# Spectral mixing with three Gauss forms summed apart, and two-bank VectorE products

## The edit

The forms are no longer combined on the 8 chunks. TensorE sums all three forms with one product of 384 columns per chunk, of 32-column weights, into the group of 32 partitions c % 4. ScalarE copies the 384 columns out in one operation, and GpSimd forms p0 - p2, p0 + p1 and p2 - p0 once per column pair. VectorE multiplies two chunks with one operation that reads two neighbouring PSUM banks (768 elements). The replication works on pairs of chunks, two pairs ahead; the mixing of a pair of chunks follows each replication. The row products write 64 partitions each, twice as many as before. The negated attention (ATN) is not made any more. PSUM is one tensor of eight banks in the program, with the same banks underneath.

```diff
@@ DMA issues: the counts of rep_psum and bx_ready are per pair of chunks (4 for a column pair, 8 before)
@@ GpSimd
+                gp.wait_ge(S["skip_used"], 8 * (L + 1))
                 for kp in range(KP_COUNT[L]):
-                    nk = 2 if kp < NKP - 1 else 1
-                    for c in range(8):
-                        k = (KP_BASE[L] + kp) * 8 + c
-                        form = lambda f: at(BX + 384 * (k % NBX) + KY * f, [[3 * KY, nk], [1, KY]])
-                        gp.wait_ge(S["bx_ready"], k + 1)
-                        nc.gpsimd.tensor_tensor(form(1), form(0), form(1), add).then_inc(S["comb_ready"], 1)
+                    kk = KP_BASE[L] + kp
+                    cols = 2 if kp < NKP - 1 else 1
+                    form = lambda f: at(AS + 384 * (kk % 2) + KY * f, [[3 * KY, cols], [1, KY]])
+                    mode = lambda f: at(YR + 384 * kp + KY * f, [[3 * KY, cols], [1, KY]])
+                    gp.wait_ge(S["acc_used"], kk + 1)
+                    nc.gpsimd.tensor_tensor(mode(0), form(0), form(2), sub)
+                    nc.gpsimd.tensor_tensor(mode(1), form(0), form(1), add)
+                    nc.gpsimd.tensor_tensor(mode(2), form(2), form(0), sub).then_inc(S["modes_made"], 1)
@@ ScalarE
-                    act.wait_ge(S["bx_used"], 2 * (kk + 1))
-                    if kp == 0:
-
-                        act.wait_ge(S["skip_used"], 8 * (L + 1))
-                    for f, part, scale in ((0, 1, 1.0), (1, 0, 1.0), (2, 1, -1.0)):
-                        last = nc.scalar.activation(at(YR + 384 * kp + 64 * f, [[192, cols], [1, 64]]),
-                                                    pat(3 + 3 * (kk % 2), 64 * cols * part, [[64, cols], [1, 64]]), ACT.Copy, scale=scale)
-                    last.then_inc(S["acc_used"], 1)
+                    act.wait_ge(S["bx_used"], 4 * (kk + 1))
+                    if kk >= 2:
+                        act.wait_ge(S["modes_made"], kk - 1)
+                    n = 3 * KY * cols
+                    nc.scalar.activation(sb[:, AS + 384 * (kk % 2):AS + 384 * (kk % 2) + n], bank[6 + kk % 2][:, 0:n], ACT.Copy).then_inc(S["acc_used"], 1)
@@ TensorE
-                pe.wait_ge(S["attn_ready"], L + 1)
...
-                REP = (0, 1, 2, 7)
-
-                def rep(m):
-
-                    kp = m // 2
+
+                def rep(i):
+
+                    kp, pair = divmod(i, 4)
                     nk = 2 if kp < NKP - 1 else 1
...
-                    for r in range(4):
-                        if m >= 1:
-
-                            pe.wait_ge(S["bx_ready"], 8 * KP_BASE[L] + 4 * m - 3 + r)
-                        c = 4 * (m % 2) + r
-                        mm(bank[REP[r]][:, 0:3 * KY * nk], sb[0:96, SEL:SEL + 512].bitcast(bf16)[:, 128 * c:128 * c + 128], moving, start=True, stop=True).then_inc(S["rep_psum"], 1)
+                    if i >= 2:
+                        pe.wait_ge(S["bx_ready"], 4 * KP_BASE[L] + i - 1)
+                    for r in range(2):
+                        c = 2 * pair + r
+                        last = mm(bank[2 * (i % 2) + r][:, 0:3 * KY * nk], sb[0:96, SEL:SEL + 512].bitcast(bf16)[:, 128 * c:128 * c + 128], moving, start=True, stop=True)
+                    last.then_inc(S["rep_psum"], 1)
 
                 def to_rows(kp):
 
                     kk = KP_BASE[L] + kp
-                    pe.wait_ge(S["acc_used"], kk + 1)
+                    pe.wait_ge(S["modes_made"], kk + 1)
...
                     for half in range(2):
                         for j in range(cols):
-                            o = YR + 192 * (2 * kp + j) + 64 * half
-                            last = mm(bank[4 + kk % 2][:, 64 * half + 32 * j:64 * half + 32 * j + 32], sb[:, o:o + 128], cst(C_STK, 32), start=True, stop=True)
+                            for part in range(2):
+                                o, c = YR + 192 * (2 * kp + j) + 64 * (half + part), 64 * half + 32 * j
+                                last = mm(bank[4 + kk % 2][64 * part:64 * part + 64, c:c + 32], sb[:, o:o + 64], cst(C_STK, 32), start=True, stop=True)
                     last.then_inc(S["sy_psum"], 1)
 
+                pairs = 4 * KP_COUNT[L]
                 rep(0)
-                for m in range(2 * KP_COUNT[L]):
...
-                    if m + 1 < 2 * KP_COUNT[L]:
-                        rep(m + 1)
-                    if second and kp:
+                rep(1)
+                for i in range(pairs):
+                    kp, pair = divmod(i, 4)
                     kk = KP_BASE[L] + kp
+                    n = 3 * KY * (2 if kp < NKP - 1 else 1)
+                    pe.wait_ge(S["bx_ready"], 4 * KP_BASE[L] + i + 1)
+                    if i + 2 < pairs:
+                        rep(i + 2)
+                    if pair == 0 and kk >= 2:
+                        pe.wait_ge(S["acc_used"], kk - 1)
+                    for r in range(2):
+                        c = 2 * pair + r
+                        o = BX + 384 * c
+                        last = mm(bank[6 + kk % 2][32 * (c % 4):32 * (c % 4) + 32, 0:n], sb[:, ATP + 32 * c:ATP + 32 * c + 32], sb[:, o:o + n],
+                                  start=c < 4, stop=c >= 4, skip_group_check=True)
+                    last.then_inc(S["bx_used"], 1)
+                    if pair == 2 and kp:
                         to_rows(kp - 1)
-                    if not second and kk >= 2:
-                        pe.wait_ge(S["acc_used"], kk - 1)
-
-                    pe.wait_ge(S["comb_ready"], 8 * KP_BASE[L] + 4 * m + 4)
-                    for part, at_, f in ((0, ATP, 1), (1, ATP, 0), (1, ATN, 2)):
-                        for r in range(4):
-                            c = 4 * second + r
-                            k = 8 * kk + c
-                            last = mm(bank[3 + 3 * (kk % 2)][32 * r:32 * r + 32, n * part:n * part + n], sb[:, at_ + 32 * c:at_ + 32 * c + 32],
-                                      at(BX + 384 * (k % NBX) + KY * f, [[3 * KY, nk], [1, KY]]), start=not second and f == 1, stop=second == 1 and f != 0, skip_group_check=True)
-                    last.then_inc(S["bx_used"], 1)
@@ VectorE
-                v.tensor_scalar(sb[:, ATN:ATN + 256], sb[:, ATP:ATP + 256], -1.0, None, mult).then_inc(S["attn_ready"], 1)
...
-                    for c in range(8):
-                        k = kk * 8 + c
+                    for pair in range(4):
+                        k = kk * 4 + pair
                         dve.wait_ge(S["rep_psum"], k + 1)
-                        if k >= NBX:
-
-                            dve.wait_ge(S["bx_used"], k // 4 - 1)
-                        o = BX + 384 * (k % NBX)
-                        x = XC + 384 * (kk % 3)
-                        v.tensor_tensor(sb[:, o:o + n], bank[(0, 1, 2, 7)[c % 4]][:, 0:n], sb[:, x:x + n], mult).then_inc(S["bx_ready"], 1)
+                        if k >= 4:
+
+                            dve.wait_ge(S["bx_used"], k - 3)
+                        v.tensor_tensor(at(BX + 768 * pair, [[384, 2], [1, n]]), pat(2 * (pair % 2), 0, [[512, 2], [1, n]]),
+                                        at(XC + 384 * (kk % 3), [[0, 2], [1, n]]), mult).then_inc(S["bx_ready"], 1)
```

More of the change, by code:

```diff
@@ L165, in at_part, with __init__, __getitem__ @@
             return bass.AP(tensor=t, offset=off, ap=[[t.shape[1], n]] + [list(d) for d in dims])
-        bank = [ctx.enter_context(nc.psum_tensor(f"bank{i}", [128, 512], f32)) for i in range(8)]
+        psum = ctx.enter_context(nc.psum_tensor("bank", [128, 8 * 512], f32))
+        class Bank:
+            def __init__(self, i):
+                self.first = 512 * i
+            def __getitem__(self, key):
+                rows, cols = key
+                lo, hi = cols.start or 0, 512 if cols.stop is None else cols.stop
+                return psum[rows, self.first + lo:self.first + hi]
+        bank = [Bank(i) for i in range(8)]
         scratch_xn = nc.dram_tensor("scratch_xn", [NI, H, W], f32)
@@ L178, in pat @@
         def pat(bk, off, dims, lo=0, hi=128):
-            return bass.AP(tensor=bank[bk], offset=off + lo * 512, ap=[[512, hi - lo]] + [list(d) for d in dims])
+            return bass.AP(tensor=psum, offset=512 * bk + off + lo * 4096, ap=[[4096, hi - lo]] + [list(d) for d in dims])
         NPIX = NI * W
@@ L211, in build @@
         AF, BP = U, U + 3 * NA
-        ATP, ATN, SSA = (BP + 3168 + 256 * i for i in range(3))
+        ATP, SSA = BP + 3168, BP + 3168 + 512
         MT = SSA + 256
@@ L231, in build @@
         TG = FF
-        assert XC + 3 * 384 <= SB and ZC + 1024 <= XT and BX + NBX * 384 <= XC and 2 * KU * 128 <= NPIX
+        AS = BX + NBX * 384
+        assert XC + 3 * 384 <= SB and ZC + 1024 <= XT and AS + 2 * 384 <= XC and 2 * KU * 128 <= NPIX
         HH = GG
@@ L298, in build @@
             zeroed t_ready z_ready z_pool_ready z_used gout_psum exp_in exp_ready
-            mixT_in mixT_psum mixT_ready attn_ready xt_loaded
```

(29 more changed lines are left out.)

## The computation

```python
out = jnp.einsum('bhts,bhsd->bhtd', attn_w, vs)
...
def _spec_conv(x, w, out_hw):
    xf = jnp.fft.rfft2(x, norm='forward')
    top = jnp.einsum('bimn,iomn->bomn', xf[:, :, :m1, :m2], wc[0])
    bot = jnp.einsum('bimn,iomn->bomn', xf[:, :, -m1:, :m2], wc[1])
```

## Baseline

| what | before |
|---|---|
| median of 3 runs | 881.79 us (875.65 to 885.18) |
| profiled execution | 876.46 us |
| span of its slowest core (core 5) | 874.7 us |
| TensorE busy in the span | 666.1 us, 76% |
| VectorE busy | 566.4 us, 65% |
| GpSimd busy | 332.9 us, 38% |
| ScalarE busy | 246.9 us, 28% |
| granted TensorE clock, mean of core 5 | 0.858 |

### One profiled run, no edit

One profiled execution on the slowest core, in us unless ns is written; L12 is line 12 of the kernel. 1 busy time (PEld: TensorE's weight loads), 2 busy tenths in 40 slices (PEclk: granted clock), 3 DMA queues, 4 the chain that ended last, 5 costly groups with the idle time before them and its releaser, 6 DMA issues.

```text
span 874.7 us, 20131 instructions; the slowest of 8 cores (867.0 to 874.7 us)
## 1 busy us (share of the span) xinstructions
PE 666.1 (76%) x8068; PEld 497.2 (57%) x8068; DVE 566.4 (65%) x1583; ACT 246.9 (28%) x601; POOL 332.9 (38%) x486
## 2 busy tenths in 40 slices
PE   0597599989998528949999998961259977488896
PEld 0573466679887417527666987751113322267894
DVE  3877488847659788876987477896822322644552
ACT  0311112223575623110222347652022211041110
POOL 3657168825634575443887165543000000100000
PEclk9888699989798557988999899955598989699998
DMA  7763111120000007330111000000599996068501
GB/s 178 194 78 75 46 29 46 48 85 1 2 1 2 0 20 140 58 88 20 48 47 27 4 4 4 4 11 0 105 240 187 202 204 121 1 131 166 109 11 32
DMA packets 113966, 60.58 MB, mean 69 GB/s; under 512 B 60934, under 2 KB 104561, under 8 KB 113745
## 3 DMA queue, kind: packets, MB, share of 16 engines
q1 hardware_dynamic: 113874, 59.30, 33.6%
HBM read 47.59 MB, written 8.72 MB: 64 GB/s over the span
## 4 chain that ended last, share of the span: by engine, by line
PE 52%; DVE 20%; SPq 8%; ACT 6%; POOL 5%; DMA 5%; issue 3%; DVEq 0%; ACTq 0%
PE bank L1137 6%; PE bank L1104 5%; PE bank L1326 4%; PE bank L1344 3%; PE bank L1082 3%; PE bank L1207 3%; PE bank L1116 3%; SPq L513 3%; DMA x_tiles<-scratch_x 2%; PE bank L1166 2%; DVE low_columns L395 2%; PE bank L1175 2%; PE bank L1064 2%; PE bank L1249 2%; DVE low_columns L434 2%
## 5 line engine op out<-in xcount | busy, mean ns | idle before, releaser
L764 POOL TENSOR_TENSOR columns<-columns 128x128 f32<-128x128 f32 (+1 forms) x264 | 118.8, 451 | 67.7 <-DVE columns L1503 65.5
L1503 DVE TENSOR_TENSOR columns<-bank,columns 128x384 f32<-128x384 f32 (+1 forms) x264 | 124.3, 541 | 14.7 <-PE bank L1104 14.6
L657 POOL TENSOR_TENSOR columns<-columns 128x132 f32<-128x132 f32 (+4 forms) x70 | 51.5, 735 | 117.0 <-DVE columns L1553 90.4
L776 POOL TENSOR_TENSOR low_columns<-low_columns 128x8 f32<-128x8 f32 (+1 forms) x32 | 64.0, 2005 | 14.9 <-DVE low_columns L368 13.1
L339 PE MATMUL bank<-low_columns 128*128 128x8 f32 (+2 forms) x72 | 15.1, 330 | 68.7 <-DVE low_columns L395 55.1
L1104 PE MATMUL bank<-columns,low_columns 96*128 96x384 bf16 (+1 forms) x264 | 61.8, 332 | 6.0 <-DVE columns L1503 1.8
L1249 PE MATMUL bank<-x_tiles,columns 128*128 128x512 f32 x64 | 37.8, 746 | 36.3 <-DMA x_tiles<-scratch_x 36.3
L813 POOL MEMSET columns<- 128x4160 f32 x1 | 3.6, 3564 | 149.0 <-DVE low_columns L1729 149.0
L1137 PE MATMUL bank<-columns 128*32 128x128 f32 (+1 forms) x1584 | 57.2, 278 | 1.1 <-POOL columns L764 1.1
L1718 DVE SCALAR_TENSOR_TENSOR columns<-bank,columns 128x512 f32<-128x512 f32 x32 | 19.9, 682 | 55.2 <-ACT columns L948 55.2
L919 ACT ACTIVATE columns<-bank,low_columns 128x128 f32<-128x128 f32 x128 | 48.1, 455 | 25.7 <-PE bank L1220 17.8
(11 more groups left out here) (214 smaller groups left out, 1487.6 us busy)
## 6 DMA issues: line engine op xcount, KB each, us to landing
x_tiles<-scratch_x SPq DMA_DIRECT2D x32, 268.0 KB, 7.7
columns<-in_w3r SPq DMA_DIRECT2D x14, 520.0 KB, 9.1
columns<-in_w3i SPq DMA_DIRECT2D x14, 520.0 KB, 10.3
columns<-scratch_xb SPq DMA_DIRECT2D x32, 192.0 KB
scratch_xn<-columns SPq DMA_DIRECT2D x8, 512.0 KB, 4.1
columns<-scratch_xn SPq DMA_DIRECT2D x8, 512.0 KB, 10.8
x_tiles<-scratch_x SPq DMA_DIRECT2D x32, 67.0 KB, 5.7
low_columns<-in_x SPq DMA_DIRECT2D x4, 512.0 KB, 7.8
```

The source lines that it names most:

```text
L657: link(nc.gpsimd.tensor_tensor(o, a, b_, op), gp, "pool")
L764: nc.gpsimd.tensor_tensor(form(1), form(0), form(1), add).then_inc(S["comb_ready"], 1)
L776: nc.gpsimd.tensor_tensor(r, r, at(ROOT, [[0, n]]), ALU.pow).then_inc(S["rstd_ready"], 1)
L1503: v.tensor_tensor(sb[:, o:o + n], bank[(0, 1, 2, 7)[c % 4]][:, 0:n], sb[:, x:x + n], mult).then_inc(S["bx_ready"], 1)
```

## Timing with the edit

Slower: a run takes 4.5% more time than it did.

The changed kernel takes 919.94 us (median, 913.49 the fastest) where the kernel before takes 878.72 us (875.17 to 885.18) in the same comparison: ratio 1.0449, 95% interval 1.0392 to 1.0506, slower.

A forecast was written before the change was run, and what follows sets the result against it. TensorE and VectorE were both taken as close to the bound, with TensorE's work growing: 4 x (0.40 + 0.68) + 0.95 = about 5.3 us against 4.26, 33 times, +34 us, giving 916 us, range 892 to 938.

The forecast's parts named there:

- TensorE is as tight as VectorE in the loop before: Both layers' column-pair loops before the change: TensorE nearly gapless, both engines close to the bound, one pair taking 4.26 us.
- A replication of two chunks takes 0.40 us: TensorE in the changed loop: each of four replications per column pair was put at 0.40 us.
- A mixing block of two chunks takes 0.68 us: TensorE in the changed loop: four blocks per column pair, two groups filled, 0.68 us each, at least 0.64 us streaming.
- The row products stay near 0.95 us: TensorE, once per column pair: row products put at 0.95 us, against 0.91 us before the change.
- Four VectorE products of about 0.88 us, 3.5 us: VectorE per column pair: eight products of 3.81 us in all become four of roughly 0.88 us, 3.5 us.
- The last column pair of each layer: Each layer's end: ScalarE, three GpSimd operations, then row products, perhaps 1 us more; the dropped negated copy saves less.
- The time of 916 us: Whole kernel: 916 us expected, +34 us from 33 column pairs; slower by over 1% given a chance of 0.78.
- The other side: Mixing blocks overlap to about 0.4 us, VectorE bounds the loop at 3.6 us, kernel 861 us; over 1% faster: 0.12.

## Review

### Why the prediction was right

The forecast was 916 us; 919.94 us was measured. The main cause is what was forecast: **a mixing block now fills two of the four 32-column groups of the array, so each column pair has four blocks, each as deep as one of the two before**. A mixing block is the mixing products that TensorE issues between two replications; its depth is the number of columns that stream through its fullest group, 384 columns of two records each in both kernels. In the changed kernel a block of four records takes 0.78 us from its start to the start of the next work, and the four take 3.11 us where two blocks took 1.59 us.

The runs isolate it. With the same products issued four chunks at a time, a block of eight records, two in each group, also took 0.78 us, and the kernel 873.18 us, 0.9941 of the kernel before. With both chunks of a pair in one group, and still four blocks a column pair, a block took 1.41 us and the kernel 997.71 us. So a pair of chunks costs 1.41 us in one group, 0.78 us in two and half of 0.78 us in four. Of the 1.55 us a column pair between two groups and four, about 0.3 us is two blocks fewer at 0.14 us each beyond their depth, and the rest is depth.

Point by point:

- *TensorE is as tight as VectorE in the loop before, so a dearer mixing lengthens it directly.* Right in the main. When only the groups of the kernel before were halved, its two blocks grew by 1.33 us together, its column pair by 0.98 us, and the kernel went to 907.82 us (ratio 1.0351): the rest was time in which VectorE had paced the second replication.
- *A replication of two chunks takes 0.40 us.* 0.42 us.
- *A mixing block of two chunks takes 0.68 us, at least 0.64 us for two records of 384 columns.* 0.78 us. The floor was right: with one group instead of two a block grew by 1.41 - 0.78 = 0.63 us. But I gave the block 0.04 us on top of it and it has 0.14 us, nearly the 0.15 us that the blocks before had (0.79 us). Four blocks make 0.4 us of it.
- *The row products stay near 0.95 us.* 0.59 us. I carried the old block over, though their shape changed: 16 records with 64-column weights instead of 8 with 128-column weights. That the column pair was summed to 5.27 us and measured at 5.38 us is luck: this miss of 0.36 us cancels the 0.4 us of the mixing blocks.
- *Four VectorE products of about 0.88 us, 3.5 us.* In the changed kernel each takes 0.96 us, standing alone with a wait ahead of each; back to back, with four chunks mixed at a time, four took 3.60 us. It did not matter: with single-bank products put back the kernel took 919.15 us, and a pair of chunks took 1.20 us either way.
- *The last column pair of each layer now ends through ScalarE, three GpSimd operations and the row products, perhaps 1 us more.* From the start of the last full mixing block of layer 0 to the last row store it is 2.71 us before (182.26 to 184.97) and 3.49 us after (201.02 to 204.51), 0.8 us.
- *The time of 916 us.* It was 34 us added to a first median of 881.79 us, which is 3.9%. The kernel before then measured 878.72 us beside the changed one, and the ratio was 1.0449. So the growth was forecast somewhat too small, and the base, 3 us high, hid a part of that.
- *The other side: blocks of about 0.4 us, VectorE the bound, 861 us.* It did not come: a block beside a replication took 0.78 us from start to start. Filling four groups brings 0.39 us for each pair of chunks and a column pair of 3.86 us that VectorE bounds, but that is another kernel, and it came to 873.18 us.

The Trainium skill, TensorEngine Tiling (Array Packing), section Tiling Modes, says that tiles of the array load weights and multiply in parallel, and that a switch of the tiling mode drains TensorE. The first agrees with 0.78 us for four records in two groups and for eight in four. For the second, the start-to-start time that a block has over its depth, 0.13 to 0.15 us before, after and with one group, fits a drain ahead of the 128-column products; no run took the switch away, so it is not shown. The same page, section Theoretical Speedup, gives up to four times for a dimension of at most 32; here 1.41 us in one group against 0.39 us in four is 3.6 times.

### What to carry to other kernels

When small products are packed side by side into the array, a block costs the depth of its fullest group: count groups filled per block, not instructions or total columns. A finer software pipeline (pairs of chunks here instead of fours) can halve the packing without changing a single product, and the loop that freed VectorE and GpSimd then gets slower. Hold back the packed products until a block fills all groups, and let the other engines' steps stay finer. A shorter instruction on one engine is worth nothing in a loop whose step another engine sets, and shows up as the wait ahead of it.

### What the runs showed that was not expected

- Row products with 64-column weights into two halves of the array were cheaper than half as many with 128-column weights: 16 records in 0.59 us against 8 records in 0.91 us. Splitting them looked like an added cost. Their weight loads span 0.55 and 0.97 us, nearly the whole block in both, so the loads may set it; no run tested that.
- The granted clock falls for some 4 us at the entry of some loops and not of others. It stands at 1.00 in the middle of the loops, in the dense changed one as in the one before. Windows of three traces at the loops' first column pair (window in us, its length, then busy time and count of PE, PEld, DVE, ACT and POOL, granted clock, DMA share, GB/s). The kernel before, two windows of layer 0's loop and two of layer 1's:

```profile
113.00:117.00 4.00, 2.73 (x12) 1.23 (x11) 3.20 (x7) 0.00 (x0) 1.78 (x4) 1.00 0.00 0
117.00:121.00 4.00, 3.53 (x63) 1.96 (x67) 4.00 (x9) 0.61 (x3) 3.88 (x10) 1.00 0.10 16
...
405.00:409.00 4.00, 2.54 (x15) 1.08 (x18) 3.58 (x8) 0.00 (x0) 2.15 (x5) 0.98 0.00 0
409.00:413.00 4.00, 4.00 (x54) 2.32 (x47) 2.93 (x7) 0.17 (x1) 2.98 (x8) 0.60 0.11 30
```

The changed kernel, two windows of layer 0's loop and two of layer 1's:

```profile
112.00:116.00 4.00, 2.72 (x12) 1.31 (x14) 2.94 (x4) 0.00 (x0) 0.00 (x0) 0.83 0.00 0
116.00:120.00 4.00, 4.00 (x14) 0.56 (x12) 1.55 (x2) 0.00 (x0) 0.00 (x0) 0.50 0.00 0
...
424.00:428.00 4.00, 2.72 (x15) 1.48 (x15) 2.95 (x5) 0.00 (x0) 0.00 (x0) 1.00 0.00 0
428.00:432.00 4.00, 4.00 (x22) 0.88 (x20) 3.38 (x4) 0.08 (x1) 0.00 (x0) 1.00 0.06 15
```

Four chunks at a time, four groups filled, the second window of each loop:

```profile
119.00:123.00 4.00, 4.00 (x20) 0.64 (x12) 2.63 (x3) 0.00 (x0) 0.00 (x0) 0.50 0.07 24
...
407.00:411.00 4.00, 4.00 (x22) 0.88 (x22) 2.92 (x4) 0.00 (x0) 0.00 (x0) 0.57 0.07 23
```

In every loop TensorE is busy for only 2.3 to 2.7 us of the first 4 us, since it waits for VectorE's first products. Behind that the clock of these cores fell to 0.50 (1.2 GHz), or to a mean of 0.57 to 0.60 over a window, in layer 1 before, in layer 0 of the changed kernel, and in both layers with four groups filled, and stayed at 1.00 in the others. One core is not the kernel, though. In layer 0 it fell on five of the eight cores before, on one of eight in the changed kernel (the slowest, shown here) and on five of eight with four groups filled. In layer 1 all eight cores agree: it fell on all before and with four groups filled, and on none in the changed kernel. What decides it was not tested.

It bears on the comparison. On the cores where layer 0's loop kept its clock, the loop takes 71.4 to 71.5 us before and 88.8 to 88.9 us after, 17.4 us more, near the 17.9 us that 16 column pairs of 1.12 us make. The core shown above took 91.8 us. Layer 1's loop takes 74.9 to 75.1 us before, with the slow entry on every core, and 92.3 to 92.4 us after without it, 17.3 us more where 16 column pairs and a half make 18.5 us.

- The kernel with four groups filled gained 5 us and not the 13 us that 33 x 0.4 us make. From the first replication to the last row store, on cores with the same kind of entry, its loops took 66.5 to 66.7 us and 70.2 to 70.3 us against 71.4 to 71.5 us and 74.9 to 75.1 us, some 5 us less each, or 10 us together; both had the longer end of the changed kernel. The other part is the metric: in the profiled executions the middle of its eight cores ended some 10 us earlier than before (859.6 and 862.8 us for the two dies, against 870.9 and 871.5), but its slowest core, 873.0 against 874.7 us, only 1.7 us earlier. Why its slowest core lies further from the others was not tested.
